# Node products of a page quad written to both halves of the PSUM partitions

### Which function is being tuned?

```
for _ in range(DEPTH + 1):                      # 8 levels
    score = einsum('td,td->t', flat_x, w1s[current]) + b1s[current]
    current = current * 2 + (score > 0) + 1     # go left or right
path_weights = gelu(abs(logits))
for i in range(DEPTH + 1):
    t_i = einsum('td,tdo->to', flat_x, w2s[nodes_i]) + b2s[nodes_i]
    out = out + t_i * path_weights[:, i][:, None]
```

### What was edited?

The products of pages 0 and 1 of a quad (`h` = 0) now go to the PSUM partitions 0 to 63, and those of pages 2 and 3 (`h` = 1) to the partitions 64 to 127. `yT` becomes 128 partitions by 256 columns. Every block is cut at the border between the halves, and the order alternates between them. Blocks 0 and 1 become two matmuls of 256 columns each, so a quad has 14 products where it had 12, with the same 2560 columns in all. The parts are cut anew. ACT copies 128 x 256 elements where it copied 64 x 512, and PE turns back two 128 x 128 tiles where it turned four of 64 x 128; a turned tile holds page `j` in its first 64 columns and page `2 + j` in the others, and `finish` reads it so.

```
-        yTs = sb("yTs", [D, 4 * P])
+        yTs = sb("yTs", [P, 2 * P])
...
-        yT = vr[0:D].rearrange("p a b c -> p (a b c)")
-        yps = ws[:, 0]
+        yT = vr[:].rearrange("p a b c -> p (a b c)")[:, 0:2 * P]
+        yps = ws[:, 0].rearrange("p (j h) d -> p j h d", h=2)
...
                 z, last = zT[:, q % 2], None
-                blocks = [(0, W01 + (q >> 3), 0, 4), (1, W23 + (q >> 1), 0, 4), (2, W45 + 2 * q, 0, 2), (2, W45 + 2 * q + 1, 2, 2)]
-                blocks += [(c, blk + 4 * q + t, t, 1) for c, blk in ((3, W7), (4, W6)) for t in range(4)]
-                for n in ((0, 4), (1, 5), (2, 3, 6), (7, 8, 9, 10, 11))[part]:
-                    c, blk, page, count = blocks[n]
+                halves = ((0, 0), (1, 2))
+                blocks = [(h, 0, W01 + (q >> 3), p0, 2) for h, p0 in halves]
+                blocks += [(h, 1, W23 + (q >> 1), p0, 2) for h, p0 in halves]
+                blocks += [(h, 2, W45 + 2 * q + h, p0, 2) for h, p0 in halves]
+                blocks += [(h, c, blk + 4 * q + p0 + j, p0 + j, 1) for c, blk in ((3, W7), (4, W6)) for j in range(2)
+                           for h, p0 in halves]
+                for n in ((0, 1), (2, 3, 6, 7), (4, 5, 8, 9), (10, 11, 12, 13))[part]:
+                    h, c, blk, page, count = blocks[n]
                     rows = P if c < 4 else D + NW
-                    cols = slice(page * P, (page + count) * P)
-                    last = pe.matmul(yT[:, cols], wf[0:rows, blk, :], z[0:rows, c, cols], start=(c == 0), stop=(n == 11))
+                    src = slice(page * P, (page + count) * P)
+                    dst = slice((page - 2 * h) * P, (page - 2 * h + count) * P)
+                    last = pe.matmul(yT[h * D:(h + 1) * D, dst], wf[0:rows, blk, :], z[0:rows, c, src],
+                                     start=(c == 0), stop=(n >= 12))
...
-                for t in range(4):
-                    last = pe.transpose(yps[:, t, :], yTs[:, tile(t)], ident[0:D, 0:D])
+                for j in range(2):
+                    last = pe.transpose(yps[:, j].rearrange("p h d -> p (h d)"), yTs[:, tile(j)], ident)
...
-                                                 in1=yps[:, t, :], op0=ALU.mult, op1=ALU.add))
+                                                 in1=yps[:, t % 2, t // 2, :], op0=ALU.mult, op1=ALU.add))
```

### Where does the old version spend its time?

How to read it: one execution, slowest core, us unless ns; L and a number is a source line. 1 busy time by engine, 2 the same in 40 slices (tenths; PEclk the granted TensorE clock), 3 DMA queues, 4 the chain that set the end, 5 groups by cost and what they waited for, 6 DMA issues and landing times.

```text
span 547.8 us, 5555 instructions
## 1 busy us (share of the span) xinstructions
PE 318.3 (58%) x1670; PEld 217.8 (40%) x1671; DVE 272.4 (50%) x1133; ACT 129.7 (24%) x203; POOL 222.6 (41%) x233
## 2 busy tenths in 40 slices
PE   0040220004397995989888742250599999998650
PEld 0020110002365773758576431120356666565440
DVE  5220210010338499797979999510256666755220
ACT  0020300001544563535531100201023322330000
POOL 5777777772000000211202224677235545455510
PEclk9999999999998587565665555555579999999755
DMA  2333333440000000000000000340200000000000
GB/s 76 97 95 96 120 129 129 129 124 11 1 0 1 1 1 1 14 7 7 13 1 13 14 13 18 82 124 3 103 7 9 10 11 12 6 14 8 9 1 1
DMA packets 9964, 20.70 MB, mean 38 GB/s; under 512 B 4891, under 2 KB 5361, under 8 KB 8912
## 3 DMA queue, kind: packets, MB, share of 16 engines
q1 hardware_dynamic: 2672, 14.74, 7.9%
q0 software_dynamic: 7264, 5.62, 4.6%
HBM read 13.76 MB, written 9.08 MB: 42 GB/s over the span
## 4 chain that ended last, share of the span: by engine, by line
PE 37%; DVE 21%; issue 20%; another core or an unknown queue 13%; ACT 4%; DMA 2%; POOL 1%; DVEq 0%; POOLq 0%; SPq 0%; ACTq 0%
PE vr L596 13%; PE mm L461 2%; PE mm L584 2%; PE tree L584 2%; DVE bn L762 2%; PE mm L475 2%; PE vr L440 2%; PE ws L482 2%; PE vr L443 1%; PE tp L574 1%; PE vr L472 1%; DVE scratch L824 1%; DVE scratch L821 1%; PE vr L639 1%
## 5 line engine op out<-in xcount | busy, mean ns | idle before, releaser
L282 POOL DMA_INDIRECT slots<-pay,idx x32 | 32.3, 1010 | 185.2 <-DVE pay L744 177.9
L275 POOL DMA_INDIRECT emb<-emb,idx x96 | 90.9, 947 | 32.9 <-issue 28.9
L303 POOL DMA_INDIRECT out<-ys,roi x64 | 62.2, 972 | 69.3 <-DVE ys L963 54.6
L596 PE MATMUL vr<-scratch,wf 128*64 128x128 f32 (+3 forms) x384 | 90.1, 376 | 0.0
L596 PEld LDWEIGHTS vr<-scratch,wf 128*64 128x64 f32 (+1 forms) x384 | 47.0, 144 | 34.1 <-issue 24.2
L461 PE MATMUL mm<-xT,cw 64*128 64x512 f32 x16 | 15.6, 1075 | 53.9 <-issue 49.9
L944 DVE TENSOR_TENSOR scratch<-tree,feat 128x512 f32<-128x512 f32 x35 | 24.2, 690 | 41.8 <-PE vr L596 19.4
L832 DVE SCALAR_TENSOR_TENSOR scratch<-scratch 128x1024 f32<-128x1024 f32 x8 | 9.8, 1224 | 68.1 <-ACT scratch L343 47.5
L944 DVE TENSOR_TENSOR scratch<-mm,feat 128x512 f32<-128x512 f32 x32 | 22.0, 689 | 34.7 <-remote 26.8
L297 POOL DMA_INDIRECT slots<-pay,idx x32 | 31.1, 971 | 11.5 <-issue 9.4
L390 ACT COPY yTs<-vr 64x512 f32<-64x512 f32 x16 | 9.3, 580 | 100.1 <-PE vr L596 73.9
(11 more groups left out here) (194 smaller groups left out, 691.4 us busy)
## 6 DMA issues: line engine op xcount, KB each, us to landing
wf<-nodes SPq DMA_DIRECT2D x3, 1376.0 KB
slots<-xov SPq DMA_DIRECT2D x3, 1344.0 KB
emb<-slots SPq DMA_DIRECT2D x8, 336.0 KB
emb<-emb,idx POOLq DMA_INDIRECT x96
xov<-slots SPq DMA_DIRECT2D x1, 1344.0 KB, 5.6
wf<-nodes SPq DMA_DIRECT2D x1, 1312.0 KB
slots<-pay,idx POOLq DMA_INDIRECT x64, 2.5
out<-ys,roi POOLq DMA_INDIRECT x64
```

Source lines behind the costliest of these rows:

```text
L275: pool.indirect_dma_start(emb[:, t, j, :], None, table, bass.IndirectOffsetOnAxis(idx[:, j, t:t + 1], 0)).then_inc(g_emb[g], 16)
L282: pool.indirect_dma_start(slots, bass.IndirectOffsetOnAxis(idx1[:, t:t + 1], 0), pay[:, t, :], None, bounds_check=SLOTS - 1, oob_is_err=Fa ...
L303: pool.indirect_dma_start(rows_out, bass.IndirectOffsetOnAxis(roi[:, n:n + 1], 0), ys[:, n, :], None, bounds_check=B * T - 1, oob_is_err=F ...
L596: last = pe.matmul(yT[:, cols], wf[0:rows, blk, :], z[0:rows, c, cols], start=(c == 0), stop=(n == 11))
```

### How long did it take before?

| | |
|---|---|
| median of 3 runs | 427.46 us |
| span of the profiled execution | 547.8 us |
| PE busy in the span | 318.3 us (58%) |
| DVE busy | 272.4 us (50%) |
| POOL busy | 222.6 us (41%) |
| ACT busy | 129.7 us (24%) |
| mean granted TensorE clock, as a share of 2.4 GHz | 0.784 |
| line 596, node products, PE | 384 passes, 90.1 us busy |

### What happened to the run time?

New time over old: 0.9643, so faster.

The changed kernel takes 410.21 us in the median (406.89 to 419.25, five runs) beside 426.88 of the kernel before in the same set of runs (424.26 to 427.96): a ratio of 0.9643, interval 0.9593 to 0.9693. The forecast was 407, range 391 to 418. Two later sets gave 411.60 (ratio 0.9559, 0.9481 to 0.9637) and 409.67 us (0.9612, 0.9566 to 0.9658).

What follows compares the result with a forecast made beforehand. PE was taken to bound the page loop at 7.42 us a quad. The change would save 34 us there, but POOL's in-order scatters would leave 20.7: 427.5 - 20.7 = 406.8 us, range 391 to 418.

Steps and rivals of the forecast that it cites:

- The lower bound: PE's product parts: two products in different halves cost the time of one, 2.68 us a quad for 4.90.
- No overlap: Rival on PE's products: 4.90 us a quad stay; 447 us if changing halves costs (0.11), 427 if free (0.04).
- partial overlap: Rival on PE's products: halves overlap only in part, 6 to 7 us a quad, 413 us; chance 0.11.
- PE's list: PE's work for one quad of the page loop: 7.42 us before, 5.16 us after the change.
- the predicted alternation with DVE: Page loop: PE's 5.16 us and DVE's 5.56 alternate, 5.36; with handing-over loss 5.5 us a quad.
- The profile's span: Whole profiled execution: 34 us off the earlier profile's 547.8 us, a span of about 514.
- The prediction's own estimate: Attention stage and page loop: timed runs have hardly any of the earlier profile's long waits, 91 us of them counted.
- The 34 us of that sum: Page loop in the profile: 23.0 us from 12 steady quads, 5.3 before them, 5.5 behind.
- POOL as the end: Page loop's end: POOL's in-order scatters hold the overflow scatter until 119.9 us, so 20.7 of 34 us remain; chance 0.51.
- The mis-sized term: First overflow scatter before the change: 140.6 us after the page loop's start, with 31.6 us of DVE waits taken out.
- up to some 6.8 us a quad: Page loop: the limit of PE's time per quad up to which POOL would still set the end.
- The rival: Page loop: PE's new gaps keep the clock at 1.2 GHz, 9.8 us a quad, 465 us; chance 0.04.

Runs made afterwards that it cites:

- one-half version: The change's fourteen products and four parts against the kernel before, all written to partitions 0 to 63, with the old copy and back transposes: 427.77 us, ratio 1.0090.
- dense products: Changed kernel plus unused bf16 matmuls on PE, 22 ahead of its page-loop work, 5 after each of the first four spreads: 409.56 us, ratio 0.9564.

### Why was the prediction right?

**The halves.** Right, and to the hundredth of a microsecond in the columns: 128 more columns cost 0.80 - 0.58 = 0.22 us, the 1.72 ns a column that was read from before. Entering a part costs 0.14 us instead of 0.12 (0.17 in the last part), so the parts sum to 2.79 us where 2.68 stood. The lower bound, taken from a pair that reads two halves of the input partitions, held for pairs that write two halves of the output. "No overlap" and "partial overlap" fell together: none at all is what the one-half version has, 4.93 us.

**The quad.** PE's list is 5.28 us (5.16 predicted), and the predicted alternation with DVE is in the chain. 5.33 us a quad at a clock of 1.00, where 5.5 was taken; the 5.36 without a loss at the handing over was nearer. The copy on ACT takes 0.37 us, as read from the earlier trace rows, and stays off the chain.

**The profile's span** of 514 was wrong because it was tied to a profile whose waits no later execution had. The prediction's own estimate said so: 422.4 us for the kernel before in a second profile, 408.3 to 417.4 for after. The 34 us of that sum are right where the clock is early. DVE's last `finish` in the second profile of before, and in the changed kernel with an early clock:

```profile
387.47 0.43 DVE L963 TENSOR_TENSOR ys<-ys,emb 128x256 f32<-128x256 f32 x1
356.14 0.42 DVE L970 TENSOR_TENSOR ys<-ys,emb 128x256 f32<-128x256 f32 x1
```

Counted from the page loop's first list conversion (258.75 and 261.23), they end at 129.2 and 95.3 us: 33.8 us earlier.

**POOL as the end.** Right, and it carries the timed number: of those 33.8 us the end keeps half. Counted in the same way, the first overflow scatter was forecast at 140.6 us before and 119.9 after. The second profile of before gives 396.13 - 258.75 = 137.4; after with an early clock gives 382.00 - 261.23 = 120.8. The difference is 16.6 us where 20.7 was forecast, and the medians differ by 16.7. That these two agree so closely is luck: the two profiled runs themselves differ by 14.1 us (424.24 and 410.11), since the stage ahead of the page loop took 2.5 us longer in the second. The mis-sized term is the first: taking 31.6 us of DVE's waits out of a profile that had them leaves the loop of before 3.2 us too long. The other 0.9 is POOL's start and a pitch of 1.28. The sentence that POOL is the end "up to some 6.8 us a quad" doesn't follow from the sum: 34 us came from 1.92 us a quad, so 20.7 us are 1.17 a quad, and the end would be POOL's up to 7.42 - 1.17 = 6.25.

**The step that failed: the clock.** The rival had 0.04, on the ground that PE would still be busy for 5.16 of 5.5 us. PE was busy for 70.5 of 70.5 us at 0.50: busy time was no argument for a granted clock of 1.00. A granted clock of 0.50 in the steady stretch was among the prediction's own signs of being wrong, and it came. The price of a slow quad was right in size: 9.32 us beside the 9.8 of the rival. But the rival's 465 us assumed that it lasts for all 16 quads, and left out that POOL hides slow quads as long as it has its backlog. In the three plain executions of the changed kernel that were profiled, the clock rose at 276, about 320 and 338.9; with the last it took 391.14 - 256.51 = 134.6 us from POOL's second pass to the overflow scatter, with the middle one 383.00 - 256.57 = 126.4, with the first 123.0. That the time came out inside the range in spite of a low clock is luck in part: the backlog was in the prediction as a limit of the gain, not as what would hide slow quads.

**What stays open.** Which property of PE's work decides when the clock rises. The profiles speak for halves side by side as part of it, few as they are: it was late in five of the six profiles with them and no dense products, and early in the three with products in one half that lack the long waits, and in all four with dense products added. The changed kernel as it is shows both an early and a late rise, and no run here tells what decides between them.

### What carries over to other kernels?

Float32 products that write different halves of the output partitions ran side by side here, in both orders that were run: PE's four parts took 2.79 us where the same pieces in one half took 4.93. Before counting on the whole gain, find the in-order queue that is next: here POOL's 96 scatters, whose end, counted from the page loop's start, could be worked out to 1 us from rows of before for the early clock. And look at the granted clock in the stretch that was made lighter, not at PE's busy share.

### What was not expected of the hardware?

- A gapless PE can stand at the lower clock for 98.4 us (98.40 busy of 98.40 at 0.50), while the same cut in one half, with the whole second pass on POOL, had 0.99 in the mean from 273 to 376.
- The same program had the clock's rise at 276 us in one execution and at 338.9 in another.
- With 42 dense products early in the loop, the same work stood at 1.00 from 269 to 350 us, and the clock was up by 272 in all four profiles with them.
- A product starts ahead of an earlier one that waits for its own half: with the order changed the parts stayed at 0.81 and 1.49 us.
